# Linear attention of an AdaLN block: scores within 64 tokens on 32x64 and 64x32 tensor tiles, V through ACT and POOL

## The diff under test

A group is now 256 tokens in four sub-groups of 64 (8 positions each), and scores are formed within 64 tokens only: 64 queries x 64 keys, in tiles of 32 rows x 64 columns; the products use tiles of 64 rows x 32 columns. There are 8 groups instead of 16. Per 256 tokens the scores go from 16 matmuls of 256 columns to 32 of 128, the products with V from 32 of 128 columns to 64 of 64, those with ones from 16 of 256 to 32 of 128. One set of PSUM banks holds the products, and `den`, `rec` and `num` have one buffer each. V leaves PSUM by an ACT copy, and POOL adds its bias from there. POOL's order is turned round, so that a group's split comes two groups later. On DVE the residual of a pass comes ahead of the masks, two passes later, and the reciprocal is the last operation of a group.

```diff
-GRP = 16
+GRP = 8
...
-        ps_o = [ps(f"ps_o{i}", [P, 2, C, P]) for i in range(2)]
+        ps_o = ps("ps_o", [P, 2, 2, 2, C, SUB])
...
             def scores(n):
...
-                for e in range(C):
-                    for j in range(NJ):
...
-                        mm = pe.matmul(ps_s[j][:, e, :, :], kk[it % 2][rows, e, tok], qq[it % 2][rows, e, :, tok],
-                                       start=True, stop=True, tile_position=(j * ROWS, 0))
+                for h in range(2):
+                    for e in range(C):
+                        for j in range(NJ):
+                            if h == 0 and e == 0 and n >= 1:
+                                pe.wait_ge(m_ok, (n - 1) * NJ + j + 1)
+                            rows = slice(j * ROWS, (j + 1) * ROWS)
+                            for u in range(2):
+                                at = ((2 * g + h) * 2 + u) * SUB
+                                tok = slice(at, at + SUB)
+                                mm = pe.matmul(ps_s[j][u * SUB:(u + 1) * SUB, h, e, :, :], kk[it % 2][rows, e, tok],
+                                               qq[it % 2][rows, e, :, tok], start=True, stop=True,
+                                               tile_position=(j * ROWS, u * SUB))
...
             def attend(n):
...
-                if n >= 2:
-                    pe.wait_ge(num_ok, n - 1)
+                if n >= 1:
+                    pe.wait_ge(num_ok, n)
...
+                for h in range(2):
+                    for e in range(C):
+                        for o in range(2):
+                            for j in range(NJ):
+                                for u in range(2):
+                                    keys_u = slice(u * SUB, (u + 1) * SUB)
+                                    rows = slice(j * ROWS, (j + 1) * ROWS)
+                                    pe.matmul(ps_o[rows, u, h, 0, e, :], v_pad[it % 2][keys_u, 2 * g + h, e * NJ + j, o, :],
+                                              sm[n % 2][j][keys_u, h, e, o, :], start=(h == 0 and e == 0 and o == 0),
+                                              stop=(o == 1), skip_group_check=True, tile_position=(u * SUB, j * ROWS))
+                for h in range(2):
                     for o in range(2):
                         for j in range(NJ):
...
+                            for u in range(2):
...
+                                mm = pe.matmul(ps_o[rows, u, h, 1, :, :], ones[keys_u, o, :], sm[n % 2][j][keys_u, h, :, o, :],
...
 # POOL
+            def values(it):
...
+                for i in range(NV):
+                    pool.wait_ge(vr_ok, it * NV + i + 1)
+                    for o in range(2):
+                        ins = pool.tensor_tensor(
+                            v_pad[it % 2][:, i, :, o, o * HD:(o + 1) * HD],
+                            v_raw[i % 2].rearrange("p (h o d) -> p h o d", o=2, d=HD)[:, :, o, :],
+                            k.rows_sb[:, R_BV:R_BV + D].rearrange("p (h o d) -> p h o d", o=2, d=HD)[:, :, o, :], ALU.add)
+                    ins.then_inc(v_ok, 1)
...
 # ACT
+            def values(it):
+                for i in range(NV):
+                    act.wait_ge(vp_ok, it * NV + i + 1)
+                    if it * NV + i >= 2:
+                        act.wait_ge(v_ok, it * NV + i - 1)
+                    act.activation(v_raw[i % 2], ps_a[i % 2][:, 0:D], ACT.Copy).then_inc(vr_ok, 1)
...
 # DVE
-            values(0)
             for n in range(N):
                 it, g = divmod(n, NG)
+                if g == 0 and it >= 2:
+                    residual(it - 2)
                 masked(n)
                 if n >= 1:
                     denominators(n - 1)
-                if g == 2 and it >= 1:
-                    residual(it - 1)
-                if g == 3 and it + 1 < SG:
-                    values(it + 1)
             denominators(N - 1)
+            residual(SG - 2)
             residual(SG - 1)
```

More of the change, by code:

```diff
@@ L44 @@
 SGP = S // SG
-GRP = 16
-NG = SGP // GRP
+GRP = 8
 SGT = SGP * B
@@ L59 @@
 NB = T // BLK
-C_ID, C_MASK, C_PAR = 0, P, 2 * P
+C_ID, C_MASK, C_PAR = 0, P, P + GRP * B
 C_PAD = C_PAR + 2
@@ L497, in stage_attention @@
         HP = H // 2
+        SUB = P // 2
+        NV = SGT // P
+        NG = SGT // (2 * P)
         N = SG * NG
@@ L509, in stage_attention @@
         kk = [sb(f"kk{i}", [P, C, SGT]) for i in range(2)]
-        v_pad = [sb(f"v_pad{i}", [P, NG, HP, 2, ROWS]) for i in range(2)]
+        v_pad = [sb(f"v_pad{i}", [P, NV, HP, 2, ROWS]) for i in range(2)]
+        v_raw = [k.attn_raw[:, i * 3 * D:i * 3 * D + D] for i in range(2)]
         ones = sb("ones", [P, 2, ROWS])
[L512 to L516, removed]
+        sm = [[sb(f"sm{i}_{j}", [P, 2, C, 2, SUB]) for j in range(NJ)] for i in range(2)]
+        den = sb("den", [P, 2, 2, C, SUB])
+        rec = sb("rec", [P, 2, 2, C, SUB])
+        num = sb("num", [P, 2, 2, C, SUB])
+        an = [sb(f"an{i}", [P, 2, 2, C, SUB]) for i in range(2)]
         at_hi = [sb(f"at_hi{i}", [P, C, SGT], F32R) for i in range(2)]
@@ L520, in stage_attention @@
         ps_a = [ps(f"ps_a{i}", [P, SGT]) for i in range(2)]
-        ps_s = [ps(f"ps_s{j}", [P, C, 2, P]) for j in range(NJ)]
-        ps_o = [ps(f"ps_o{i}", [P, 2, C, P]) for i in range(2)]
+        ps_s = [ps(f"ps_s{j}", [P, 2, C, 2, SUB]) for j in range(NJ)]
+        ps_o = ps("ps_o", [P, 2, 2, 2, C, SUB])
         cst_in = sem("cst_in")
@@ L536, in stage_attention @@
         vp_ok = sem("vp_ok")
+        vr_ok = sem("vr_ok")
         v_ok = sem("v_ok")
@@ L552, in by_batch, with of_subs, of_chunk @@
         def by_batch(ap):
-            return ap.rearrange("p (g b s) -> p b g s", g=NG, b=B)
+            return ap.rearrange("p (g b s) -> p b g s", b=B, s=GRP)
+        def of_subs(half, n, u):
+            it, g = divmod(n, NG)
+            return half[it % 2][:, :, g * 2 * P:(g + 1) * 2 * P].rearrange("p c (h u t) -> p u h c t", h=2, u=2)[:, u]
         def tokens(half, it, c):
             return half[:, c, it * SGT:(it + 1) * SGT]
-        def of_group(half, it, g, c):
-            return half[:, c, it * SGT + g * P:it * SGT + (g + 1) * P]
+        def of_chunk(half, it, i, c):
+            return half[:, c, it * SGT + i * P:it * SGT + (i + 1) * P]
         def weight_piece(i):
@@ L580, in late_of @@
         def late_of(n):
-            if 0 <= n < PW + SW:
-                return n
-            return n - 4 if PW + SW + 4 <= n < LATE + 4 else None
+            first = range(2 * n, min(2 * n + 2, PW + SW))
+            return first if n < 4 else range(PW + SW + 2 * (n - 4), min(PW + SW + 2 * (n - 3), LATE))
         @block.sync
@@ L607, in late_tails, with attended @@
                 pool.tensor_tensor(lo, raw, hi.bitcast(F32), ALU.subtract).then_inc(late_lo_ok, 1)
-            for n in range(N):
-                it, g = divmod(n, NG)
-                cols = slice(g * P, (g + 1) * P)
+            def values(it):
+                if it >= 2:
+                    pool.wait_ge(pv_ok, (it - 1) * NG)
+                for i in range(NV):
[6 more added lines that the diff above has]
+                    ins.then_inc(v_ok, 1)
+            def attended(n):
                 pool.wait_ge(num_ok, n + 1)
@@ L615, in _, with attended_tails @@
                     pool.wait_ge(ahi_ok, n - 1)
-                pool.tensor_tensor(an[n % 2][:, :, :], num[n % 2][:, :, :], rec[n % 2][:, :, :], ALU.mult
+                pool.tensor_tensor(an[n % 2][:, :, :, :, :], num[:, :, :, :, :], rec[:, :, :, :, :], ALU.mult
                                    ).then_inc(an_ok, 1)
+            def attended_tails(n):
                 pool.wait_ge(ahi_ok, n + 1)
[L619 to L622, removed]
+                for u in range(2):
+                    ins = pool.tensor_tensor(of_subs(at_lo, n, u), an[n % 2][:, u, :, :, :],
+                                             of_subs(at_hi, n, u).bitcast(F32), ALU.subtract)
+                ins.then_inc(alo_ok, 1)
+            pool.wait_ge(zero_ok, 1)
+            values(0)
+            for n in range(N):
+                it, g = divmod(n, NG)
+                if n >= 2:
+                    attended_tails(n - 2)
+                for i in late_of(n):
+                    late_tails(i)
+                if g == NG - 1 and it + 1 < SG:
+                    values(it + 1)
+                if n >= 1:
+                    attended(n - 1)
+            attended_tails(N - 2)
+            attended(N - 1)
+            attended_tails(N - 1)
         @block.scalar
@@ L640, in keys @@
                                    bias=k.vec_sb[:, V_BK + e:V_BK + e + 1]).then_inc(k_ok, 1)
+            def values(it):
[4 more added lines that the diff above has]
+                    act.activation(v_raw[i % 2], ps_a[i % 2][:, 0:D], ACT.Copy).then_inc(vr_ok, 1)
             def numerators(n):
                 act.wait_ge(den_ok, n + 1)
-                if n >= 2:
-                    act.wait_ge(an_ok, n - 1)
```

(89 more changed lines are left out.)

## The computation

```python
tgt_len, bsz, embed_dim = query.shape          # 8, 256, 256
qkv = query @ in_proj_weight.T + in_proj_bias
q, k, v = jnp.split(qkv, 3, axis=-1)           # 16 heads of 16
q, k, v = relu(to_heads(q)), relu(to_heads(k)), to_heads(v)
q_ = concat([q * sin_t, q * cos_t]); k_ = concat([k * sin_t, k * cos_t])
kv = einsum('bshd,bshm->bhmd', k_, v)          # sum over the 8 tokens of one position
z = 1.0 / maximum(einsum('blhd,bhd->blh', q_, k_.sum(axis=1)), 1e-3)
attn = einsum('blhd,bhmd,blh->blhm', q_, kv, z)
x = x + (attn @ out_w.T + out_b)
```

## The kernel as it stood

| what | before |
|---|---|
| time, median of 3 runs | 1079.64 us (1078.73 to 1080.04) |
| the profiled execution, its time / its span | 1079.29 us / 1077.7 us |
| TensorE busy over the span | 994.8 us (92%) |
| DVE busy over the span | 785.8 us (73%) |
| attention stage, 440 to 551.7 us of the span: TensorE busy | 99.1 us of 111.7 |
| the same stretch: DVE / ACT / POOL busy | 88.0 / 32.2 / 33.3 us |

### Its profile

How to read it: one execution, slowest core, us unless ns; L and a number is a source line. 1 busy time by engine, 2 the same in 40 slices (tenths; PEclk the granted TensorE clock), 3 DMA queues, 4 the chain that set the end, 5 groups by cost and what they waited for, 6 DMA issues and landing times. The chain is left out here.

```text
span 1077.7 us, 24110 instructions
## 1 busy us (share of the span) xinstructions
PE 994.8 (92%) x8390; PEld 944.9 (88%) x8390; DVE 785.8 (73%) x1313; ACT 584.9 (54%) x1157; POOL 439.8 (41%) x414
## 2 busy tenths in 40 slices
PE   6999999999999999899878999499999999999994
PEld 5999999999999999666657888499999999999994
DVE  5757475757565666688956533489999999999993
ACT  5646464545555555533134333477667776667761
POOL 0061000000000000042423560279999999999995
PEclk9999999999999999999989899699999999999997
DMA  7578151515162420201100240756677776777652
GB/s 262 209 214 312 59 189 67 200 49 202 60 254 74 162 89 31 71 2 50 32 10 1 104 171 19 289 195 188 215 224 224 220 223 221 222 223 216 204 153 34
DMA packets 57059, 160.13 MB, mean 149 GB/s; under 512 B 14401, under 2 KB 32578, under 8 KB 56866
## 3 DMA queue, kind: packets, MB, share of 16 engines
q1 hardware_dynamic: 44082, 136.95, 35.3%
q0 software_dynamic: 12912, 22.25, 10.2%
HBM read 136.28 MB, written 20.80 MB: 146 GB/s over the span
## 5 line engine op out<-in xcount | busy, mean ns | idle before, releaser
L1602 DVE TENSOR_TENSOR e_w_lo<-e_w_raw,e_w_hi 128x512 fp32r<-128x512 f32 x162 | 181.5, 1160 | 4.3 <-ACT e_w_hi L1557 4.3
L616 POOL TENSOR_TENSOR b_an<-b_num,b_rec 128x256 f32<-128x256 f32 x16 | 11.7, 730 | 417.4 <-DVE b_rec L714 374.8
L1557 ACT ACTIVATE e_w_hi<-e_w_raw 128x512 fp32r<-128x512 f32 x243 | 143.0, 622 | 4.7 <-DMA e_w_raw<-in_ffn_w 4.7
L1507 POOL TENSOR_TENSOR e_w_lo<-e_w_raw,e_w_hi 128x512 fp32r<-128x512 f32 x81 | 122.5, 1512 | 31.2 <-DVE e_w_lo L1602 12.6
L382 DVE SCALAR_TENSOR_TENSOR a_hid<-a_ps_u,a_w_col,a_g_act 128x512 f32<-128x512 f32 x96 | 72.0, 750 | 80.4 <-ACT a_g_act L304 80.3
L369 DVE TENSOR_TENSOR a_w_lo<-a_w_raw,a_w_hi 128x512 fp32r<-128x512 f32 x204 | 128.3, 684 | 1.7 <-ACT a_w_hi L288 1.7
L442 PE MATMUL a_ps_g<-a_x_hi,a_w_hi 128*128 128x256 f32 x384 | 109.7, 286 | 13.0 <-DVE a_x_lo L374 9.7
L1578 ACT ACTIVATE e_h_hi<-e_hid 128x256 fp32r<-128x256 f32 x162 | 65.1, 419 | 103.4 <-DVE e_hid L1629 103.4
L385 DVE TENSOR_TENSOR a_h_lo<-a_hid,a_h_hi 128x512 fp32r<-128x512 f32 x96 | 66.5, 692 | 70.5 <-ACT a_h_hi L309 70.5
L304 ACT ACTIVATE a_g_act<-a_ps_g 128x512 f32<-128x512 f32 x96 | 57.3, 597 | 108.7 <-PE a_ps_u L444 108.7
L288 ACT ACTIVATE a_w_hi<-a_w_raw 128x512 fp32r<-128x512 f32 x204 | 112.6, 615 | 3.6 <-DMA a_w_raw<-in_cond_w 3.6
(11 more groups left out here) (216 smaller groups left out, 3327.2 us busy)
## 6 DMA issues: line engine op xcount, KB each, us to landing
e_w_raw<-in_ffn_w SPq DMA_DIRECT2D x81, 768.0 KB, 6.7
a_w_raw<-in_cond_w SPq DMA_DIRECT2D x68, 768.0 KB, 4.4
x_slots<-a_slots POOLq DMA_DIRECT2D x27, 258.0 KB, 5.1
e_x_raw<-x_slots SPq DMA_DIRECT2D x27, 258.0 KB, 2.8
e_b<-in_be POOLq DMA_DIRECT2D x27, 128.0 KB, 5.3
a_x_raw<-in_xT SPq DMA_DIRECT2D x8, 256.0 KB, 5.0
b_x_raw<-in_xT SPq DMA_DIRECT2D x8, 256.0 KB, 3.8
d_x_raw<-x SPq DMA_DIRECT2D x8, 256.0 KB, 2.6
```

The costliest lines, as they stand in the source:

```text
L1507: pool.tensor_tensor(w_lo[:, slot, cols], w_raw[slot][:, cols], w_hi[:, slot, cols].bitcast(F32), ALU.subtract).then_inc(wd_lo_ok, 1)
L1557: act.activation(w_hi[:, slot, cols], w_raw[slot][:, cols], ACT.Copy).then_inc(w_hi_ok, 1)
L1602: dve.tensor_tensor(w_lo[:, slot, cols], w_raw[slot][:, cols], w_hi[:, slot, cols].bitcast(F32), ALU.subtract).then_inc(w_lo_ok, 1)
```

## Timing with the edit

The edit saved 0.95% of the run time.

The changed kernel takes 1070.29 us (median of 4 runs, 1068.27 to 1071.12), the kernel before 1079.27 us in the same series. The ratio is 0.9905, with a 95% interval of 0.9889 to 0.9921: faster by 0.95%. By the medians that is 9.0 us, by the ratio some 10.

The account below looks back on a forecast made before the run. TensorE was taken to bound most of the attention stage, DVE only the last pass. Tiles -13.6, V and residual -1, end +4, V's longer way and single buffer +1.5 gave -9 us: 1071 us, range 1061 to 1084.

Parts of the forecast that it names:

- What bounds the stage: Attention stage: TensorE sets most of it; masks, clamp and reciprocal on DVE set the pace only in the last pass.
- The term of the tiles: Scores and products in attention: 4.2 us instead of 5.9 per 256 tokens, about 13.6 us saved over eight steps.
- The term of V: V's bias and the residual leave DVE's busy spots, sparing TensorE perhaps a microsecond in all.
- V's longer way and the single product buffer: Cost in the attention stage of V's longer way and only one product buffer, priced at 1.5 us.
- The end: Last group's clamp, reciprocal, product and split: TensorE's idle time grows from 4.44 to about 8.5 us, 4 us more.
- The slower way: Rival: small TensorE matmuls start no closer than 28 ns, 7.2 us per 256 tokens, about 1086 us; one chance in four.

## Afterwards

### Why the prediction was right, and where its sum was not

The main cause of the gain, 1070.29 us against 1079.27 (ratio 0.9905, 0.9889 to 0.9921), is that eight tiles of 32x64 or 64x32 work side by side: scores and products of 256 tokens take TensorE 3.5 us in one go, where two groups of 128 tokens with four tiles side by side took 5.9. From the first scores to the last product its busy time fell from 87.2 to 68.7 us. Most of these 18.5 us were lost again, to waits for instructions (10.5 us) and to a longer end (3.4 us). So the net gain has a second cause of the same size: TensorE no longer waits 5.5 us for the PSUM banks of V. With V's new way, POOL's new order and the residual's new place, but the old tiles, the kernel took 1075.45 us against 1080.66 (0.9952, 0.9933 to 0.9971), half of the gain; the new tiles and larger groups, which weren't run apart, bring the other half, some 5 us more.

Both causes are shown. The forecast of 1071 us was hit within a microsecond, and that was luck in part: the time of the tiles was put too high (4.2 us for 256 tokens, 3.5 measured), what the wait for V would give back too low (a microsecond, 5.5 measured), the waits for instructions at nothing (10.5 us), and the errors cancelled.

**What bounds the stage.** The prediction said that TensorE sets most of the stage and DVE only the last pass. That held, but for three waits for V: in the kernel before TensorE was busy for 87.2 of the 94.0 us from the first scores to the last product, and with the old tiles and DVE relieved by 5.6 us only the waits for V got shorter. In the last pass DVE ran from 524.1 us to the last clamp without an idle time that the profile lists, and the scores of two groups there took TensorE 1.95 and 2.65 us instead of 1.15. The stretch fell to 81.2 us with the change, as TensorE's work did.

**The term of the tiles.** It put 4.2 us in place of 5.9 for 256 tokens, 13.6 us over eight groups. The array does better, 3.5 us, which would be 19 us. But within most groups' 512 loads and matmuls TensorE runs dry: seven waits of 0.8 to 1.9 us, 10.5 us in all, with no releaser in the profile, each ending 1.2 to 1.5 us after the end of a 16 KB packet of instructions. With the ones streamed by half as many matmuls (448 per group) the waits fell to 4.2 us and the kernel to 1061.27 us; with twice as many (640) they rose to 17.4 us and the time to 1084.84. This is what the prediction didn't see. It counted the doubled instructions, and meant the array's pace by it, not their supply. Per group the term came out at 3.5 + 1.3 = 4.8 us, a gain of about 9 us instead of 13.6.

**The term of V.** "Perhaps a microsecond in all" for taking V and the residual out of DVE's way was far too small. TensorE had waited 5.5 us for the banks of V, behind DVE's reciprocal, and that was to be read from the list of waits before. With these parts of the change alone, and the old tiles, the wait fell to 1.2 us and the kernel was 5.2 us faster; in the whole change the wait is gone. The 1.5 us that were set aside for V's longer way and the single product buffer came out at 0.4 us of waiting for the buffer and 0.8 for the split of a pass, and none for V.

**The parts don't add.** Groups of twice the size make one reciprocal of 3.35 us out of two of 1.75. With V put back behind it on DVE the wait for V's banks grew to 8.8 us and the kernel took 1082.87 us, slower than the kernel before (1.0024, 1.0007 to 1.0041). With V still on DVE, but ahead of the reciprocal, it took 1071.69 us against 1081.99 (0.9922, 0.9896 to 0.9947). So the new tiles need V's banks to come free early, and DVE can do it as well as ACT and POOL. What the old tiles would gain with V ahead of the reciprocal on DVE wasn't run.

**The end.** Four microseconds more were forecast for the last clamp, reciprocal, product and split, as the last group has twice the tokens; the wait of TensorE grew from 4.4 to 7.8 us, by 3.4. In the timeline of the changed kernel:

```profile
528.84 0.69 DVE L749 TENSOR_SCALAR b_den<-b_ps_o 128x512 f32<-128x512 f32 x1 [3.74 <-PE b_ps_o L873]
529.57 3.35 DVE L753 RECIPROCAL b_rec<-b_den 128x512 f32<-128x512 f32 x1
533.05 1.27 POOL L634 TENSOR_TENSOR b_an<-b_num,b_rec 128x512 f32<-128x512 f32 x1 [4.29 <-issue]
534.35 0.72 ACT L698 ACTIVATE b_at_hi<-b_an 128x256 fp32r<-128x256 f32 x2 [4.19 <-POOL b_an L634]
535.15 1.41 POOL L640 TENSOR_TENSOR b_at_lo<-b_an,b_at_hi 128x256 fp32r<-128x256 f32 x2 [0.83 <-ACT b_at_hi L698]
536.61 0.80 PE L111 MATMUL b_ps_a<-b_at_hi,b_w_hi 128*128 128x512 f32 x1 [7.81 <-POOL b_at_lo L640]
```

Each step starts where the one before ends. Clamp, reciprocal, product and the two splits took 0.42, 1.75, 0.72, 0.42 and 0.73 us before, and take 0.69, 3.35, 1.27, 0.72 and 1.41 now.

**The slower way.** It was said that small matmuls might not start closer together than 28 ns, the old pace of the products with V. They do: all 128 products with V of a group start within 1.27 us (488.40 to 489.66 us of the changed kernel), one every 10 ns. The Trainium skill, page "TensorE: Matmul & The Clock Gate", section "Wait — 56ns, not 53.3ns?", gives about 25 ns as the least distance of two starts; for tiles side by side the measurement here decides against it. The limit that did bind lies one step earlier, in the supply of instructions. The Trainium skill, page "Runtime: NRT & Kernel Launch", section "Instruction fetch mechanics", says that instructions come in blocks of 16 KiB, and that this is mostly hidden; the packets of 16 KB agree, and in this stage it wasn't hidden, 10.5 us of it.

Summed up by the traces: 18.5 us less work on TensorE from the first scores to the last product, 5.5 us of waits for V and 1.2 for a mask gone, some 12 us of new waits (10.5 for instructions, the rest for the single product buffer, the split and the queries), 3.4 us more at the end: some 9.5 us gained, of the 11.0 by which the spans of the two profiled executions differ. The last output projection and what follows it give the rest. What the clock does with it (below) is contained in the first number.

### What to carry to other kernels

Smaller tiles side by side pay as long as the instructions keep up: count loads and matmuls of a burst, not only columns, and where two matmuls of the same weights can be one with twice the columns, do it, since the same work with 448 instead of 512 instructions was another 9 us faster. When groups are made larger, look at what stands in line behind their longest operation: with V behind the doubled reciprocal the kernel was 0.24% slower than before the change, with V ahead of it 0.78% faster. And read the list of waits before pricing a side part: the 5.5 us for V's banks stood there.

### What the runs showed of the hardware that was not expected

- TensorE starts fp32 matmuls on tiles of 64x32 every 10 ns (128 within 1.27 us); on tiles of 32x64, with twice the columns, 64 take 1.14 us up to the first product, 17.8 ns each. Both are at a granted clock of 1.00 (2.4 GHz). At this pace its instructions run out within a burst of 512 loads and matmuls. In the stretch shown it went on about 1.5 us after a packet of 16 KB that took 1.2 us had ended, and every other such wait of the five runs with these tiles ended 1.2 to 1.6 us after a packet.
- The granted clock can fall after such idle times, but they don't decide it alone. In the changed kernel TensorE stood idle for 5.0 us in five pieces between 511.7 and 521.8 us; then the granted clock was 0.66 in the mean of 522 to 527 us, and the matmuls of the third output projection started every 0.43 us (1.2 GHz), where those of the second started every 0.23 us at the full clock. The view is TensorE's timeline of the changed kernel:

```profile
524.41 0.63 PE L112 MATMUL b_ps_a<-b_at_lo,b_w_hi 128*128 128x512 f32 x1
524.84 0.63 PE L113 MATMUL b_ps_a<-b_at_hi,b_w_lo 128*128 128x512 f32 x1
```

With V on DVE ahead of the reciprocal TensorE stood idle just as long there, 5.0 us in five pieces between 511.2 and 521.2 us, and the clock stayed at 1.00 through the whole stretch. The windows from 522 to 527 us, first of the changed kernel, then of that one:

```profile
522.00:527.00 5.00, 5.00 (x76) 3.71 (x78) 3.10 (x1) 0.80 (x3) 1.28 (x1) 0.66 0.00 0
522.00:527.00 5.00, 4.88 (x202) 3.67 (x200) 2.90 (x2) 0.79 (x3) 1.28 (x1) 1.00 0.01 3
```

What else the clock goes by stays open here.
